# A decoder layer on one core: mask added on VectorE, moments by bn_aggr, last steps reordered

## What was changed

The mask is loaded onto all 128 partitions (a broadcast load), and its negative form mneg is made there in four VectorE instructions in steps 4 to 7, the test for any valid token in step 8. The matmul of ones with the mask row goes; instead one VectorE instruction adds mneg to the scores, writes the sum to SBUF (prob) and takes the maximum; the exponential then reads prob. Memory scores of the next batch wait for the maximum instead of the exponential. bn_aggr and one addition take the place of seven small instructions. turn_x1(0) moves into the step before the last, ahead of token_weights, and x1_turned(0) behind causal_weights there; both maxima of batch 0 move ahead. At the end the second half's add goes ahead of the first half's normalisation.

```diff
-        mrow = sb("mrow", [1, B, S2 // 4], I32)
-        mneg = sb("mneg", [1, B, S2], F32R)
-        mval = sb("mval", [1, B])
+        mrow = sb("mrow", [P, B, S2 // 4], I32)
+        mneg = sb("mneg", [P, B, S2])
+        mval = sb("mval", [P, B])
...
-                sp.dma_start(mrow[:, :, :], mask).then_inc(ld_mask, 16)
+                sp.dma_start(mrow[:, :, :], mask.broadcast_to([P, B, S2 // 4])).then_inc(ld_mask, 16)
...
                 pe.wait_ge(ld_con, 16)
-                pe.wait_ge(mval_ok, 1)
-                pe.matmul(ps[:, 7, 0:B], ones[0:1, :], mval[:, :], start=True, stop=True).then_inc(pe_valid, 1)
...
 # memory_scores(b, tt) on TensorE (the waits of turn_x1(b) change in the same way)
                     if b > 0:
-                        pe.wait_ge(t_prob, TT * b)
+                        pe.wait_ge(t_max, TT * b)
                         pe.wait_ge(t_pTs[0], b)
                     o = ps[:, SCORE_BANK[tt], :]
-                    pe.matmul(o, one_r[:, :], mneg[:, b, :], start=True, stop=False)
                     for k in range(KT):
-                        mm = pe.matmul(o, x1T[:, tt, k, :], ctxf[:, b, k, :], start=False, stop=(k == KT - 1))
+                        mm = pe.matmul(o, x1T[:, tt, k, :], ctxf[:, b, k, :], start=(k == 0), stop=(k == KT - 1))
...
                     project_vg(u + 1, 1)
+                    if u == LAST - 1:
+                        turn_x1(0)
                     token_weights(u)
...
                 for u in range(LAST):
                     step(u)
-                turn_x1(0)
                 last_step()
...
 # exp_memory on ScalarE
-                    if b > 0:
-                        act.wait_ge(t_pT, TT * (b - 1) + tt + 1)
-                    act.activation(prob[:, tt, :], ps[:, SCORE_BANK[tt], :], ACT.Exp, bias=nmax[:, b, tt:tt + 1],
+                    act.activation(prob[:, tt, :], prob[:, tt, :], ACT.Exp, bias=nmax[:, b, tt:tt + 1],
...
+                def mask_row(b):
+                    if b == 0:
+                        ve.wait_ge(ld_mask, 16)
+                    ve.tensor_scalar(mneg[:, b, :], mrow[:, b, :].bitcast(U8), -NEG, NEG, ALU.mult, ALU.add).then_inc(mask_ok, 1)
+
+                def any_valid():
+                    ve.tensor_reduce(mval[:, :], mrow[:, :, :], AX, ALU.max).then_inc(mval_ok, 1)
+                    ve.wait_ge(mval_ok, 1)
+                    ve.tensor_scalar(valid[:, :], mval[:, :], 1.0, None, ALU.min).then_inc(valid_ok, 1)
...
 # moments
-                    ve.tensor_tensor(st[:, 0, tiles], bn[:, tiles, 1], bn[:, tiles, 4], ALU.add)
-                    ve.tensor_tensor(st[:, 1, tiles], bn[:, tiles, 1], bn[:, tiles, 4], ALU.subtract)
-                    ve.tensor_tensor(st[:, 2, tiles], bn[:, tiles, 2], bn[:, tiles, 5], ALU.add).then_inc(s_st, 1)
-                    ve.wait_ge(s_st, n + 1)
-                    ve.tensor_scalar(mean[:, b, tiles], st[:, 0, tiles], 0.5, None, ALU.mult)
-                    ve.scalar_tensor_tensor(out=st[:, 3, tiles], in0=st[:, 1, tiles], scalar=0.25, in1=st[:, 1, tiles], op0=ALU.mult, op1=ALU.mult)
-                    ve.tensor_scalar(st[:, 4, tiles], st[:, 2, tiles], 1.0 / D, eps, ALU.mult, ALU.add).then_inc(s_mean, 1)
-                    ve.wait_ge(s_mean, n + 1)
-                    ve.tensor_tensor(var[:, b, tiles], st[:, 3, tiles], st[:, 4, tiles], ALU.add).then_inc(s_var, 1)
+                    for tt in range(tiles.start, tiles.stop):
+                        ins = ve.bn_aggr(mv[:, b, tt, :], bn[:, tt, :])
+                    ins.then_inc(s_mv, 1)
+                    ve.wait_ge(s_mv, n + 1)
+                    ve.tensor_scalar(var[:, b, tiles], mv[:, b, tiles, 1], eps, None, ALU.add).then_inc(s_var, 1)
...
 # max_memory
-                    ve.tensor_reduce(smax[:, b, tt:tt + 1], ps[:, SCORE_BANK[tt], :], AX, ALU.max).then_inc(t_max, 1)
+                    if b == 0 and tt == 0:
+                        ve.wait_ge(mask_ok, B)
+                    if b > 0:
+                        ve.wait_ge(t_pT, TT * (b - 1) + tt + 1)
+                    ve.tensor_tensor_reduce(prob[:, tt, :], ps[:, SCORE_BANK[tt], :], mneg[:, b, :], 1.0, 4 * NEG, ALU.add, ALU.max,
+                                            smax[:, b, tt:tt + 1]).then_inc(t_max, 1)
...
 # step(u) on VectorE
-                    if u == 0:
-                        ve.tensor_scalar(mneg[:, :, :], mrow[:, :, :].bitcast(U8), -NEG, NEG, ALU.mult, ALU.add)
-                        ve.tensor_copy(one_r[:, :], ones[0:1, :]).then_inc(mask_ok, 1)
+                    if 4 <= u < 4 + B:
+                        mask_row(u - 4)
+                    if u == 8:
+                        any_valid()
...
                     causal_weights(u)
+                    if u == LAST - 1:
+                        x1_turned(0)
...
 # last_step on VectorE
                     accumulate(LAST - 2)
-                    x1_turned(0)
                     scaled_scores(LAST)
                     gated(LAST - 1)
                     max_scores(LAST)
+                    max_memory(0, 0)
                     gates(LAST, 1)
                     moments_x1(1)
                     low_outputs(LAST - 1)
-                    max_memory(0, 0)
+                    max_memory(0, 1)
                     slot_weights(LAST)
-                    max_memory(0, 1)
...
-                for n in range(B - 1, len(OUT_PARTS)):
-                    add_ffn(n)
-                    moments_x3(n)
-                    norm_out(n)
+                add_ffn(B - 1)
+                moments_x3(B - 1)
+                add_ffn(B)
+                norm_out(B - 1)
+                moments_x3(B)
+                norm_out(B)
```

More of the change, by code:

```diff
@@ L126, in decoder_layer @@
         ctxt = sb("ctxt", [P, B, MT, D])
-        mrow = sb("mrow", [1, B, S2 // 4], I32)
-        mneg = sb("mneg", [1, B, S2], F32R)
-        mval = sb("mval", [1, B])
+        mrow = sb("mrow", [P, B, S2 // 4], I32)
+        mneg = sb("mneg", [P, B, S2])
+        mval = sb("mval", [P, B])
         valid = sb("valid", [P, B])
-        one_r = sb("one_r", [1, P], F32R)
         w1raw = sb("w1raw", [P, KT, DFF])
@@ L135, in decoder_layer @@
         bn1, bn2, bn3 = (sb(n, [P, TT, 6]) for n in ("bn1", "bn2", "bn3"))
[L136 to L139, removed]
+        mv1, mv2, mv3 = (sb(n, [P, B, TT, 2]) for n in ("mv1", "mv2", "mv3"))
+        var1, root1 = (sb(n, [P, B, TT]) for n in ("var1", "root1"))
+        var2, root2 = (sb(n, [P, B, TT]) for n in ("var2", "root2"))
+        var3, root3 = (sb(n, [P, B, TT]) for n in ("var3", "root3"))
         x1T = sb("x1T", [P, TT, KT, P])
@@ L188, in decoder_layer @@
         stored = sem("stored")
[L190 to L193, removed]
+        w1_hi, w1_ok, mask_ok, mval_ok, valid_ok = (
+            sem(n) for n in ("w1_hi", "w1_ok", "mask_ok", "mval_ok", "valid_ok"))
+        t_bn1, t_mv1, t_var1, t_root1, t_x1, t_x1T, t_x1Ts = (
+            sem("t_" + n) for n in ("bn1", "mv1", "var1", "root1", "x1", "x1T", "x1Ts"))
         t_sc, t_max, t_nmax, t_prob = (sem("t_" + n) for n in ("sc", "max", "nmax", "prob"))
         t_pT, t_pTs = sem("t_pT"), (sem("t_pTs0"), sem("t_pTs1"))
-        t_pinv, t_pval, t_r, t_x2p, t_bn2, t_st2, t_mean2, t_var2, t_root2, t_x2 = (
-            sem("t_" + n) for n in ("pinv", "pval", "r", "x2p", "bn2", "st2", "mean2", "var2", "root2", "x2"))
+        t_pinv, t_pval, t_r, t_x2p, t_bn2, t_mv2, t_var2, t_root2, t_x2 = (
+            sem("t_" + n) for n in ("pinv", "pval", "r", "x2p", "bn2", "mv2", "var2", "root2", "x2"))
         t_x2T, t_x2h, t_x2l, t_rprod, t_rz, t_rt, t_rw = (sem("t_" + n) for n in ("x2T", "x2h", "x2l", "rprod", "rz", "rt", "rw"))
@@ L202, in decoder_layer @@
         w2_hi, w2_ok = sem("w2_hi"), sem("w2_ok")
-        t_y, t_yb, t_x3, t_bn3, t_st3, t_mean3, t_var3, t_root3, t_out = (
-            sem("t_" + n) for n in ("y", "yb", "x3", "bn3", "st3", "mean3", "var3", "root3", "out"))
+        t_y, t_yb, t_x3, t_bn3, t_mv3, t_var3, t_root3, t_out = (
+            sem("t_" + n) for n in ("y", "yb", "x3", "bn3", "mv3", "var3", "root3", "out"))
         ws1_raw = sc[:, 0:256].rearrange("p (k c) -> p k c", k=KT)
@@ L428, in _ @@
                 slot_inner(1)
-                pe.wait_ge(valid_ok, 1)
                 slot_inner(2)
@@ L448, in memory_scores @@
                         pe.wait_ge(ac_swk, UNITS)
-                        pe.wait_ge(mask_ok, 1)
                     if b > 0:
-                        pe.wait_ge(t_prob, TT * b)
+                        pe.wait_ge(t_max, TT * b)
                         pe.wait_ge(t_pTs[0], b)
                     o = ps[:, SCORE_BANK[tt], :]
-                    pe.matmul(o, one_r[:, :], mneg[:, b, :], start=True, stop=False)
                     for k in range(KT):
-                        mm = pe.matmul(o, x1T[:, tt, k, :], ctxf[:, b, k, :], start=False, stop=(k == KT - 1))
+                        mm = pe.matmul(o, x1T[:, tt, k, :], ctxf[:, b, k, :], start=(k == 0), stop=(k == KT - 1))
```

(35 more changed lines are left out.)

## What the kernel has to compute

```python
x = layernorm(x + slot_attention(x, Wq, Wk, Wv, Wg, Wo, Ws1, Ws2, bs2, g_norm))   # 16 heads of 128, 64 slots
# memory attention: 512 memory tokens c for each batch, mask (4, 512) bool
scores = jnp.einsum('bsd,bmd->bsm', x, c) / jnp.sqrt(256)
scores = jnp.where(mask[:, None, :], scores, -1e30)
readout = jnp.einsum('bsm,bmd->bsd', softmax(scores), c)
x = layernorm(x + jnp.where(jnp.any(mask, -1)[:, None, None], readout, 0))
# feed-forward, weighted by a router: every token is selected
x = layernorm(x + sigmoid(x @ router_w + router_b)[..., None] * (gelu(x @ w1 + b1) @ w2 + b2))
# layernorm(x) = (x - mean) / sqrt(var + 1e-5), over the 256 features
```

## The kernel as it stood

| | |
|---|---|
| median of 3 runs | 538.6 us (537.37 to 539.66) |
| the profiled execution | 535.87 us, span 534.0 us |
| TensorE busy | 509.2 us (95% of the span) |
| VectorE busy | 429.9 us (81%) |
| ScalarE busy | 307.8 us (58%) |
| GpSimd busy | 268.4 us (50%) |
| the chain that ended last | TensorE 90%, VectorE 3%, issue 1%, ScalarE 1% |
| granted TensorE clock, mean | 0.995 of full speed |

### One profiled run, no edit

One profiled execution on the slowest core, in us unless ns is written; L12 is line 12 of the kernel. 1 busy time (PEld: TensorE's weight loads), 2 busy tenths in 40 slices (PEclk: granted clock), 3 DMA queues, 4 the chain that ended last, 5 costly groups with the idle time before them and its releaser, 6 DMA issues.

```text
span 534.0 us, 10800 instructions
## 1 busy us (share of the span) xinstructions
PE 509.2 (95%) x3612; PEld 442.8 (83%) x3612; DVE 429.9 (81%) x920; ACT 307.8 (58%) x845; POOL 268.4 (50%) x216
## 2 busy tenths in 40 slices
PE   4699999999999999999999999999999969999994
PEld 4588888888888888888888888888888836879794
DVE  4878888888888888888888888888888968877585
ACT  4455756565666566656665665567556623625632
POOL 2445755484558455745574557456645625112020
PEclk9989999999999999999999999999999999999999
DMA  8093020002001100200020002000000020000001
GB/s 290 40 360 139 1 83 3 21 1 86 18 3 23 64 21 0 74 14 21 2 85 0 21 2 85 1 20 2 1 2 2 0 80 1 1 1 22 20 1 39
DMA packets 5591, 22.05 MB, mean 41 GB/s; under 512 B 545, under 2 KB 1825, under 8 KB 4002
## 3 DMA queue, kind: packets, MB, share of 16 engines
q1 hardware_dynamic: 5538, 21.38, 11.1%
HBM read 20.33 MB, written 1.05 MB: 40 GB/s over the span
## 4 chain that ended last, share of the span: by engine, by line
PE 90%; DVE 3%; issue 1%; ACT 1%; POOL 0%; POOLq 0%; DVEq 0%; ACTq 0%
PE ps L279 51%; PE ps L334 5%; PE ps L367 4%; PE ps L344 3%; PE ps L381 3%; PE ps L383 3%; PE ps L382 3%; PE ps L479 3%; PE ps L390 3%; PE ps L335 2%; PE ps L456 2%; PE ps L368 1%; PE ps L352 1%; PE ps L358 1%; PE ps L346 1%; PE ps L324 1%
## 5 line engine op out<-in xcount | busy, mean ns | idle before, releaser
L1225 POOL TENSOR_TENSOR rot<-rot,con 128x512 f32<-128x512 f32 x64 | 82.0, 1281 | 75.9 <-ACT rot L596 72.1
L596 ACT ACTIVATE rot<-ps 64x512 f32<-64x512 f32 x128 | 76.0, 594 | 47.6 <-DVE rot L857 46.1
L279 PE MATMUL ps<-xh,wh 128*128 128x256 f32 x256 | 79.2, 309 | 6.5 <-DVE wl L945 6.5
L279 PE MATMUL ps<-xl,wh 128*128 128x256 f32 x256 | 73.2, 286 | 0.0
L279 PE MATMUL ps<-xh,wl 128*128 128x256 f32 x256 | 73.2, 286 | 0.0
L1246 POOL TENSOR_TENSOR rstd<-ss,con 128x4 f32<-128x4 f32 x32 | 32.6, 1019 | 78.6 <-DVE ss L919 78.6
L647 ACT ACTIVATE sq<-ps 128x512 f32<-128x512 f32 x32 | 19.1, 598 | 76.0 <-PE ps L383 76.0
L279 PEld LDWEIGHTS ps<-xh,wh 128*128 128x128 f32 x256 | 49.6, 194 | 11.9 <-DVE xl L959 6.5
L888 DVE RECIPROCAL enzT<-cum 128x256 f32<-128x256 f32 x32 | 56.1, 1753 | 1.1
L279 PE MATMUL ps<-wh,xh 128*128 128x512 f32 x128 | 55.5, 434 | 0.2 <-POOL wl L1250 0.2
L622 ACT ACTIVATE ee<-ps,nmx 128x64 f32<-128x64 f32 x128 | 38.5, 312 | 25.6 <-DVE nmx L900 25.6
(11 more groups left out here) (151 smaller groups left out, 1502.5 us busy)
## 6 DMA issues: line engine op xcount, KB each, us to landing
wraw<-w_pairs SPq DMA_DIRECT2D x7, 1088.0 KB, 4.9
woraw<-wo_pairs SPq DMA_DIRECT2D x8, 256.0 KB, 2.6
ctxf<-ctx_feat SPq DMA_DIRECT2D x1, 2048.0 KB, 8.7
ctxt<-ctx_tok SPq DMA_DIRECT2D x1, 2048.0 KB, 13.2
acc<-x_tok SPq DMA_DIRECT2D x1, 1024.0 KB, 9.1
w1raw<-w SPq DMA_DIRECT2D x1, 1024.0 KB, 15.2
rot<-w SPq DMA_DIRECT2D x1, 1024.0 KB, 4.9
ctxf<-x_feat SPq DMA_DIRECT2D x1, 768.0 KB, 7.3
```

Of the source, the lines that this page charges most:

```text
L279: mm = pe.matmul(o, a, b, start=first and n == 0, stop=last and n == len(ops) - 1)
L596: return act.activation(o, i, ACT.Copy)
L1225: po.tensor_tensor(heads(dst[:, :]), heads(src[:, :]), sin2, ALU.mult).then_inc(done, 1)
```

## A guess before measuring

TensorE was taken to bound the kernel, 95% busy and 90% of the chain. Gains of 1.7 (mask matmuls), 1.9 net (last step), 0.4 (moments) and 1.3 us (end) sum to 5.3, from 538.6 to 533.3 us, range 531.3 to 535.8.

## On the chip

Faster: a run takes 1.0% less time than it did.

The kernel after took 532.65 us (median of 4 runs, 531.02 to 533.17); the kernel before, over 4 runs, 538.76. The ratio is 0.9896, 95% interval 0.9874 to 0.9918: 4.4 to 6.8 us faster. The forecast was 533.3, in a range of 531.3 to 535.8.

What follows compares the result with a forecast made beforehand.

Steps and rivals of the forecast that it cites:

- Mask matmuls of batches 2 and 3: In gapless TensorE work, four mask matmuls each cost 0.42 us of chain; removing them gains 1.7 us.
- The same of batch 1: Mask matmuls of batch 1 run while x2 of batch 0 is awaited; removing them gives nothing.
- The turn one step earlier: In the last step, TensorE's 2.02 us stand for the x1 copy and a mask matmul both go, some 2.4 us.
- The second maximum ahead of the last slot weights: In the last step, this maximum, 0.68 us plus scaling, gives back about 0.5 us after the shorter moments.
- bn_aggr and an addition: Before the first x2 turn, seven small instructions of 0.81 us become about 0.4, worth 0.4 us.
- The end: At the end, the second half's add moves under the inverse root's wait and moments shrink twice: 0.5 + 0.8 = 1.3 us.
- The wider load: Ahead of the constants, 256 KB may cost under 1 us; VectorE idles again behind it, so nothing is counted.
- The mask rows and the validity test in steps 4 to 8: About 3 us more VectorE work in steps 4 to 8, which have slack there; no cost counted.

## Review

### Why the prediction was right in its time, and in which terms it wasn't

The forecast was faster by 5.3 us, 533.3 us; the kernel took 532.65, faster by 6.1 (4.4 to 6.8). The main cause is what it named: work and waits taken off the path in the last two steps, in the interleaved tail and after the last matmul. Between the profiled executions these three stretches lost 3.06, 1.71 and 1.40 us. Tried one by one, each counts: with the turn of x1 alone put back into the last step the kernel took 535.95 us, with the moments and the order of the end put back 536.9; the kernel before without its mask matmuls took 534.26 instead of 538.2. By these medians the three come to 11.5 us, more than the 6.1: some terms go the other way (below), and the kernels differ in how many of their runs had a high mean clock, so the sizes are taken from the traces. Term by term:

- *Mask matmuls of batches 2 and 3, 0.42 us each on TensorE's gapless path, 1.7 us in all.* Right in place, too small. Without the mask matmuls alone the tail, from the first x2 turn to the last batch's first add, fell from 70.94 to 68.49 us, 2.45 us. The score matmuls behind a mask matmul are longer too: two groups took 4.66 us with it and 3.44 without, 0.61 for each mask matmul. The mistake was to take a matmul's price from its own row instead of the whole group's.
- *The same of batch 1 gives nothing.* Right: the stretch from the last slot scores to the first x2 turn was 21.94 and 21.93 us with and without.
- *The turn one step earlier takes away TensorE's wait of 2.02 us and a mask matmul, 2.4 us.* Right. With the turn alone put back the stretch from the slot scores of step 30 to those of step 31 grew by 2.95 us, of which 2.02 was the wait and 0.93 matmuls at the lower clock; without the mask matmuls alone it was 0.44 us shorter.
- *The second maximum ahead of the last slot weights gives 0.5 us back after shorter moments.* Right, 0.36: from the last slot scores to the first x2 turn the kernel after needs 21.91 us where its clock holds, before 21.94. With the moments put back it needs 22.70, so the shorter moments save 0.79 there (0.40 in the last step, 0.39 before the turn), and what is left over, 0.76, is put down to the maximum, whose place wasn't tried by itself.
- *bn_aggr and an addition save 0.4 us before the first x2 turn.* Right in size (from the add to the turn 5.77 instead of 6.16 us), but one place was missed: the first batch's moments in step 30 are on the chain too, behind them the next rotation. With the old moments the stretch from the slot scores of step 30 to those of step 31 was 0.34 us longer.
- *The end, 1.3 us.* Right: 1.40 measured from the last batch's first add to the end (8.02 to 6.62); with the moments and the old order put back it was 8.05.
- *The wider load delays the first product with the constants by under 1 us and costs nothing in the end, since VectorE idles again behind it.* Wrong, the one step that failed in its reason. The next idle time of VectorE behind the wait for the constants (1.92 us) was itself a wait for ScalarE, whose work comes from the same product with the constants, so the whole start moved: the product by 2.16 us, from 10.23 to 12.39, the first slot scores from 25.59 to 27.72. In all four traces with the wide load in front these came at 26.94 to 27.72, in all four without at 25.59 to 25.92. With the load moved behind the others (and two tiles moved by 32 bytes, which changed none of their matmuls' times) the kernel took 529.79 us beside 532.75 on one chip, and one pair of runs at equal mean clock was 1.5 us apart; with the load alone moved it took 531.75, not clear of the kernel after. That the load costs time at the start is shown; how much of it reaches the end isn't settled. The Trainium skill, "DMA: Bandwidth & Descriptors", Queues, rings and completion order, says that a DMA engine takes up the descriptors of one ring in ring order; the trace agrees: the constants landed 7.1 to 7.8 us after their issue behind the wide load, 5.7 to 6.3 without it ahead.
- *The mask rows and the validity test in steps 4 to 8 cost nothing.* Not contradicted: from the slot scores of step 1 to those of step 30 it was 376.4 and 377.4 us in two traces without these instructions, and 376.7 to 377.8 in six with them.
- Not foreseen: the matmuls of the second feed-forward product got slower, 5.76 us instead of 5.46 for 48 of them at full granted clock, about 0.7 us in all. Why stays open: with the two weight tiles moved by 32 bytes, to multiples of 64 bytes, it was 5.76 us again.

So the mechanism of the gains was right, but that the sum came so near is in part luck, since errors cancelled: the gains were 6.7 us by the terms above, some 1.4 more than forecast, half of that the mask matmuls, against 1.1 to 2.1 us at the start for the load and 0.7 for the slower matmuls. The traces add up to 4.0 us of gain where the clock holds. The profiled execution of the kernel before, 535.87 us at a mean granted clock of 0.995, was itself about 1.2 us shorter than five other runs of it at that clock (536.75 to 537.43), which makes 5.2 of the measured 6.1. Another 0.7 us is that the first slot scores came later in the first trace of the kernel after than in the second (27.72 and 27.04 us).

### What to carry to other kernels

Before a load is made wider, look at which loads stand behind it in its queue and who waits for them; idle time behind that wait is no slack if it is a wait for another engine that depends on the same load. Price an instruction that is removed by the whole group it stands in, before and after, not by its own row. Where a stretch alternates between engines, small VectorE instructions can be on the path at each hand-over: follow the chain through every place where a helper is called, not only the most visible one.

### What the runs showed of the hardware that wasn't expected

- The low clock (1.2 GHz) comes at different places in executions of the same kernel, in or right behind stretches where TensorE waits between its work: between the last slot scores and the first x2 turn in one execution of the kernel after (23.34 instead of 21.91 us, TensorE busy for 6.98 of the 10 us before), at the start of the tail in another (70.50 instead of 69.23 us, about 1 us behind a wait of 1.93 us). The stretch lost 1.3 to 1.4 us each time. The kernel before ran in 536.58 us at a mean granted clock of 0.998 and in 542.99 at 0.982. Runs that differ by under 1% are best compared at the same mean clock.
- With a matmul with one row of weights ahead of them, four ordinary matmuls took 1.91 us instead of 1.72, besides the 0.42 us of that matmul.
- The same 48 matmuls, at full granted clock and gapless, took 5.46, 5.60 and 5.76 us in the kernel before, with the old moments put back, and in the kernel after; the cause isn't known. In the kernel after they start 0.12 us apart whether VectorE works beside them or not.
